# Projecting the context's keys and values of two cross-attentions ahead, inside layer 1's second feed-forward

### What does this kernel compute?

```python
# sublayer 6: 32 experts, each token goes to the one with the highest logit
logits = x @ router_w.T + router_b
e = argmax(logits)                       # out[t] of the expert e of token t
out = relu(relu(x @ w1[e] + b1[e]) @ w2[e] + b2[e])

# sublayer 8 ("keys"): keys and values come from ctx, not from x; 16 heads of width 8
q, k, v = split(x @ q_w.T + q_b), split(ctx @ k_w.T + k_b), split(ctx @ v_w.T + v_b)
out = softmax(where(mask[:, None, None, :] > 0, -inf, q @ k.T / sqrt(8))) @ v

# sublayer 11 ("full"): the same with other weights, a mask per row, an output projection
q, k, v = split(x @ Wq + bq), split(ctx @ Wk + bk), split(ctx @ Wv + bv)
out = (softmax(where(mask, q @ k.T / sqrt(8), -1e9)) @ v) @ Wo + bo
```

### Which lines change?

The keys and values of sublayers 8 and 11 are no longer projected there. Sublayer 6 loads the 16 chunks of `ctx_T`, projects each with four weights (64 products in all), copies the results on ScalarE and stores them in four DRAM tensors `ctx_kv` of 128 x 8192. The first 16 products lie between routing and counting, the other 48 behind the second count and ahead of the first group of slots. Sublayers 8 and 11 load `k_T` and `v_in` instead of `cT_in`; ScalarE still lays out the values in `v_blocks`, now from `v_in`. The loads wait for other events than before, and so do some steps that share a PSUM bank.

```diff
-ODD_WEIGHTS, EVEN_WEIGHTS = 2900, 1540
+ODD_WEIGHTS, EVEN_WEIGHTS = 2900, 2100
...
@@ attention: load_operands(c)
                     if c.shift(-2).exists:
-                        sp.wait_ge(v_ready, done(c.shift(-2), VP))
-                        hold(sp)
+                        if stored is None:
+                            sp.wait_ge(v_ready, done(c.shift(-2), VP))
+                            hold(sp)
+                        else:
+                            sp.wait_ge(q_ready, done(c.shift(-2)))
+                            hold(sp)
+                            sp.wait_ge(v_copied, done(c.shift(-2), 2 * VP))
+                            hold(sp)
+                            sp.wait_ge(spread, done(c.shift(-2), PER))
+                            hold(sp)
...
-                    if cross:
+                    if stored is not None:
+                        for got, m in zip((k_T, v_in), stored):
+                            sp.dma_start(got[:, p, :], m[:, tile_cols(c, CHUNK)]).then_inc(loaded[p], 16)
+                    elif cross:
...
@@ attention: project(c, n)
                     pe.matmul(near[:, :], (wq_s, wqs_s if rope else None)[n][:, :], moving_x(c), start=True, stop=True)\
                         .then_inc(q_ready, 1)
+                    if stored is not None:
+                        return
...
@@ attention: TensorE's body(c)
-                        if 0 <= k - V_AT < VP and c.shift(1).inside(CHUNKS):
+                        if 0 <= k - V_AT < VP and c.shift(1).inside(CHUNKS) and stored is None:
                             project_values(c.shift(1), k - V_AT)
...
@@ attention: copy_values(c, n)
-                    src = far if rope and n == 0 else near
-                    act.wait_ge(v_ready, nth(c, VP, n + 1))
+                    if stored is not None:
+                        src = v_first_chunk if c is first.c else v_in[:, c.u % 2, :]
+                        if c is not first.c:
+                            act.wait_ge(loaded[c.u % 2], operands_landed(c))
+                    else:
+                        src = far if rope and n == 0 else near
+                        act.wait_ge(v_ready, nth(c, VP, n + 1))
...
@@ moe_small
+        KINDS = 2 * len(ahead)
+        PRODUCTS = KINDS * CHUNKS
+        EARLY = min(16, PRODUCTS)
+        kv_bank = (xT_bank, turn_bank)
...
+                def load_ctx(c):
+                    if c >= 4:
+                        sp.wait_ge(kv_ready, KINDS * (c - 3))
+                    sp.dma_start(ctx_in[:, c % 4, :], dram["ctx_T"][:, chunk_cols(c)]).then_inc(ctx_landed[c % 4], 16)
+
+                def store_ctx(n):
+                    c, kind = divmod(n, KINDS)
+                    sp.wait_ge(kv_copied, n + 1)
+                    sp.dma_start(ahead[kind // 2][3][kind % 2][:, chunk_cols(c)], kv_out[:, n % 4, :])\
+                        .then_inc(kv_stored[n % 4], 16)
+                    if kind == KINDS - 1 and c + 4 < CHUNKS:
+                        load_ctx(c + 4)
+
+                for c in range(4 if ahead else 0):
+                    load_ctx(c)
+                for n in range(EARLY):
+                    store_ctx(n)
                 for j in range(3):
                     for g in (0, 2):
                         load_expert(sp, j, g)
+                for n in range(EARLY, PRODUCTS):
+                    store_ctx(n)
                 for j in range(XRING - 1):
                     load_slots(j)
...
+                def project_ctx(n):
+                    c, kind = divmod(n, KINDS)
+                    wk_s, wv_s, _ = projections[kind // 2]
+                    if kind == 0:
+                        pe.wait_ge(ctx_landed[c % 4], 16 * (c // 4 + 1))
+                    if n >= 2:
+                        pe.wait_ge(kv_copied, n - 1)
+                    out = kv_bank[n % 2]
+                    if kind % 2 == 0:
+                        last = pe.matmul(out[:, :], wk_s[:, :], ctx_in[:, c % 4, :], start=True, stop=True)
+                    else:
+                        for m in range(CHUNK // S):
+                            for r in range(2):
+                                last = pe.matmul(out[64 * r:64 * r + 64, 64 * m:64 * m + 64],
+                                                 ctx_in[:, c % 4, S * m:S * m + S], wv_s[:, r, :], start=True, stop=True)
+                    last.then_inc(kv_ready, 1)
+
                 def turn(j):
+                    if j == 0 and ahead:
+                        pe.wait_ge(kv_copied, PRODUCTS)
...
-                for part in range(PARTS):
-                    route(part)
-                    count(part)
+                route(0)
+                for n in range(0, 3 * EARLY // 8):
+                    project_ctx(n)
+                count(0)
+                for n in range(3 * EARLY // 8, 3 * EARLY // 4):
+                    project_ctx(n)
+                route(1)
+                for n in range(3 * EARLY // 4, EARLY):
+                    project_ctx(n)
+                count(1)
+                for n in range(EARLY, PRODUCTS):
+                    project_ctx(n)
...
+                def copy_ctx(n):
+                    kind = n % KINDS
+                    act.wait_ge(kv_ready, n + 1)
+                    if n >= 4:
+                        act.wait_ge(kv_stored[n % 4], 16 * (n // 4))
+                    if kind % 2 == 0:
+                        act.activation(kv_out[:, n % 4, :], kv_bank[n % 2][:, :], ACT.Identity,
+                                       bias=projections[kind // 2][2][:, 0:1]).then_inc(kv_copied, 1)
+                    else:
+                        act.activation(kv_out[:, n % 4, :], kv_bank[n % 2][:, :], ACT.Copy).then_inc(kv_copied, 1)
+
+                for n in range(EARLY):
+                    copy_ctx(n)
                 for j in range(3):
                     for g in (1, 3):
                         load_expert(act, j, g)
+                for n in range(EARLY, PRODUCTS):
+                    copy_ctx(n)
```

More of the change, by code:

```diff
@@ L1272, in attention @@
 def attention(net, final, name, wq, wk, wv, dv=HD, bq=None, bk=None, bv=None, wo=None, bo=None,
-              cross=False, scale=1.0, mask=None, rope=False, lambdas=None):
+              cross=False, scale=1.0, mask=None, rope=False, lambdas=None, stored=None):
     nc, dram = net.nc, net.dram
@@ L1291, in attention @@
     wq_s = sub.load([128, 128], wq)
[L1292 to L1299, removed]
+    if stored is None:
+        wk_s = sub.weight([128, 128])
+        for r, w in enumerate(wk if isinstance(wk, list) else []):
+            sub.loads.append((wk_s[:, :].rearrange("p (k r d) -> p k r d", k=8, r=2)[:, :, r, :], w))
+        if not isinstance(wk, list):
+            sub.loads.append((wk_s[:, :], wk))
+        wv_s = sub.weight([128, 2, 8 * dv])
+        for r, w in enumerate(wv):
+            sub.loads.append((wv_s[:, r, :] if len(w.shape) == 2 else wv_s[:, r, :].rearrange("p (k d) -> p k d", k=8), w))
     column = "(p o) -> p o"
     bq_s = sub.load([128, 1], bq.rearrange(column, o=1)) if bq is not None else None
-    bk_s = sub.load([128, 1], bk.rearrange(column, o=1)) if bk is not None else None
+    bk_s = sub.load([128, 1], bk.rearrange(column, o=1)) if bk is not None and stored is None else None
     wo_s = sub.load([128, 128], wo) if wo is not None else None
@@ L1322, in attention @@
             sub.loads.append((lam_in[:, k, :], v.rearrange("(o n) -> o n", o=1).to_broadcast([128, HD])))
-    cT_first = sub.load([128, CHUNK], dram["ctx_T"][:, chunk_cols(0)]) if cross else net.x_T[:, chunk_cols(0)]
+    if stored is not None:
+        k_first_chunk, v_first_chunk = (sub.load([128, CHUNK], m[:, chunk_cols(0)]) for m in stored)
+    elif cross:
+        cT_first = sub.load([128, CHUNK], dram["ctx_T"][:, chunk_cols(0)])
+    else:
+        cT_first = net.x_T[:, chunk_cols(0)]
     mask_first = None
@@ L1349, in attention @@
         xT_in = sb("xT_in", [128, 2, CHUNK])
-        cT_in = sb("cT_in", [128, 2, CHUNK]) if cross else xT_in
+        cT_in = (sb("cT_in", [128, 2, CHUNK]) if cross else xT_in) if stored is None else None
+        v_in = sb("v_in", [128, 2, CHUNK]) if stored is not None else None
         x_res = sb("x_res", [128, 2, PER, D]) if row is not None else x_in
@@ L1392, in attention @@
         last = Tile(last_chunk(), PER - 1)
-        n_loads = 1 + cross + {"keys": 1, "full": 2}.get(mask, 0)
+        n_loads = 1 + (cross if stored is None else 2) + {"keys": 1, "full": 2}.get(mask, 0)
         QK = 2 if rope else 1
@@ L1471, in project @@
                         if c.shift(-1).exists:
-                            pe.wait_ge(v_copied, done(c.shift(-1), 2 * VP))
+                            if stored is None:
+                                pe.wait_ge(v_copied, done(c.shift(-1), 2 * VP))
+                            else:
+                                pe.wait_ge(q_copied, done(c.shift(-1)))
                         if c.shift(-4 - late).inside(CHUNKS) and not final and not rope:
@@ L1580, in output @@
```

(53 more changed lines are left out.)

### What does the profiler show before the change?

One profiled execution on the slowest core, in us unless ns is written; L12 is line 12 of the kernel. 1 busy time (PEld: TensorE's weight loads), 2 busy tenths in 40 slices (PEclk: granted clock), 3 DMA queues, 4 the chain that ended last, 5 costly groups with the idle time before them and its releaser, 6 DMA issues. The chain is left out here.

```text
span 3328.5 us, 83232 instructions
## 1 busy us (share of the span) xinstructions
PE 2751.5 (83%) x28622; PEld 1955.7 (59%) x28638; DVE 2167.9 (65%) x6016; ACT 1826.2 (55%) x3466; POOL 1816.2 (55%) x1744
## 2 busy tenths in 40 slices
PE   2999967989997999736389989996888779997895
PEld 2999845756654666514256655664444446665895
DVE  3012456568886788652578877776999778886126
ACT  0555446446665666402156657775566777673452
POOL 5751765348887555354655546663133755553625
PEclk9999978999998999855599999997999889997997
DMA  9887720301111211127311112220000011222785
GB/s 331 261 269 236 220 74 18 8 21 40 51 50 39 69 68 66 49 83 195 101 49 55 60 48 88 80 91 29 1 1 1 4 26 59 79 68 72 232 254 167
DMA packets 321560, 308.85 MB, mean 93 GB/s; under 512 B 110950, under 2 KB 244489, under 8 KB 320908
## 3 DMA queue, kind: packets, MB, share of 16 engines
q1 hardware_dynamic: 279644, 255.42, 25.4%
q0 software_dynamic: 16384, 33.59, 3.4%
q10 hardware_dynamic: 25264, 16.40, 1.6%
HBM read 167.28 MB, written 60.69 MB: 68 GB/s over the span
## 5 line engine op out<-in xcount | busy, mean ns | idle before, releaser
L972 DVE TENSOR_TENSOR moe_first_tile_y<-moe_first_out_ps,moe_first_expert_w 128x256 f32<-128x256 f32 x85 | 35.9, 424 | 244.3 <-PE moe_first_out_ps L1106 244.1
L1926 POOL TENSOR_TENSOR causal_k_blocks<-causal_k_T,headmask 128x1024 f32<-128x1024 f32 x64 | 121.3, 1898 | 95.6 <-PE causal_scores L1531 94.1
L1926 POOL TENSOR_TENSOR alibi_k_blocks<-alibi_k_T,headmask 128x1024 f32<-128x1024 f32 x64 | 121.3, 1896 | 91.0 <-PE alibi_scores L1531 90.0
L830 POOL DMA_INDIRECT moe_first_token_y<-slot_y,moe_first_slots x128 | 125.1, 977 | 82.4 <-DMA slot_y<-moe_first_tile_y 44.1
L1106 PEld LDWEIGHTS moe_first_out_ps<-moe_first_expert_w,moe_first_hid 128*128 128x128 f32 x1360 | 164.9, 192 | 4.3
L1926 POOL TENSOR_TENSOR full_k_blocks<-full_k_T,headmask 128x1024 f32<-128x1024 f32 x64 | 120.7, 1897 | 81.7 <-PE full_scores L1531 79.8
L1106 PE MATMUL moe_first_out_ps<-moe_first_expert_w,moe_first_hid 128*128 128x128 f32 x1360 | 165.2, 275 | 0.0
L1180 POOL DMA_INDIRECT slot_x<-x_tok,moe_first_slots x128 | 125.0, 976 | 66.0 <-issue 38.1
L3227 PE MATMUL L_ffn_experts<-weights_odd,x_T 128*128 128x512 f32 x256 | 137.8, 621 | 14.9 <-ACT L_ffn_expert_out L3327 13.8
L1926 POOL TENSOR_TENSOR keys_k_blocks<-keys_k_T,headmask 128x1024 f32<-128x1024 f32 x64 | 120.9, 1899 | 43.7 <-PE keys_scores L1531 42.6
L3150 DVE SCALAR_TENSOR_TENSOR L_ffn_combined<-L_ffn_expert_out,L_ffn_mix,L_ffn_combined 128x128 f32<-128x128 f32 x448 | 139.1, 373 | 4.0
(11 more groups left out here) (641 smaller groups left out, 8973.7 us busy)
## 6 DMA issues: line engine op xcount, KB each, us to landing
moe_first_expert_w<-in_L_attn_experts SPq DMA_DIRECT2D x85, 578.0 KB
moe_last_expert_w<-in_L_ffn_experts SPq DMA_DIRECT2D x53, 578.0 KB
moe_first_tile_x<-slot_x SPq DMA_DIRECT2D x85, 128.0 KB, 5.1
slot_y<-moe_first_tile_y SPq DMA_DIRECT2D x85, 128.0 KB
slot_x<-blank ACTq DMA_DIRECT2D x2, 4992.0 KB, 41.6
L_ffn_tile_x<-slot_x SPq DMA_DIRECT2D x32, 256.0 KB
slot_y<-L_ffn_tile_y SPq DMA_DIRECT2D x32, 256.0 KB, 2.7
moe_last_tile_x<-slot_x SPq DMA_DIRECT2D x53, 128.0 KB, 4.0
```

Of the source, the lines that this page charges most:

```text
L830: pool.indirect_dma_start(y_in[:, p, k, r, :], None, slot_y[part][0:NTS[part] * SLOT_TILE, :], bass.IndirectOffsetOnAxis(slots[:, part, r, ...
L972: dve.tensor_tensor(y_out[:, q, :, :], out_bank[j % 2][:, 0:SLOT_TILE].rearrange("p (s d) -> p s d", s=SPAN), over(wall[:, j % RING, 2 * F ...
L1926: pool.tensor_tensor(k_blocks[:, t.p, :, :], keys.to_broadcast([128, 8, TILE]), lanes.to_broadcast([128, 8, TILE]), ALU.mult).then_inc(spr ...
```

### What were the times without the change?

| | |
|---|---|
| device time, median of 3 (lowest, highest) | 3336.2 us (3333.21, 3336.74) |
| the profiled execution's own time | 3330.84 us |
| its span | 3328.5 us |
| mean granted TensorE clock | 0.919 |
| TensorE matmul busy | 2751.5 us, 83% |
| TensorE weight load busy | 1955.7 us, 59% |
| VectorE busy | 2167.9 us, 65% |
| ScalarE busy | 1826.2 us, 55% |
| GpSimd busy | 1816.2 us, 55% |
| moved by DMA | 308.85 MB |

### Did it help?

Change in run time: +0.22%.

The changed kernel takes 3343.51 us (median of 15, 3338.71 to 3350.57) against 3336.74 us (15 runs, 3332.88 to 3340.99): a ratio of 1.0022 with a 95% interval of 1.0015 to 1.003. It is 0.22% slower.

What follows compares the result with a forecast made beforehand. Both cross-attentions were taken as bound by TensorE, with VectorE the next limit. 66 us saved there, less some 37 us of cost in layer 1's second feed-forward, left net 29 us: 3308 us, 8 times in 10 between 3282 and 3345.

Steps and rivals of the forecast that it cites:

- the second count: In layer 1's second feed-forward: six products ahead of the first count push the chain back 5 us, ending this near 1451.
- The cost, foreseen: In layer 1's second feed-forward: 48 products take 58 us, the first turn of slots comes near 1515, 37 us late.
- The named way to the other side: Late products take 2.1 us each (lower clock or store waits), 101 us in all; cost about 80 us, time 3350; slower 0.18.
- 66 us saved: Both cross-attentions: 30 us saved in each stage by removing projections from TensorE, plus 3 us in each for the first chunk.
- the first chunk: In each of the two cross-attentions: it no longer waits for cold projections, saving 3 us in each stage.
- a cap from busy times: Both cross-attentions: VectorE is the next limit at about 15 us a chunk of some 17, so 30 us count per stage.

### Why was the prediction right or wrong?

The forecast was 3308 us, faster by 0.9%; the kernel took 3343.5 us against 3336.7, 0.22% slower. The direction was wrong, through one term: what the two attentions would save.

- **The cost, foreseen.** The forecast said that the 48 products ahead of the first turn of slots take 1.2 us each at the full clock and delay the stage by 37 us, which nothing behind makes up. They took 1.14 us at a granted clock of 0.99, and with the products made and stored but both attentions projecting for themselves as before the kernel was 30.4 us slower than before. The mechanism is right, and the size 7 us too high: the second count ended 2 us earlier than assumed, the products took 55 us in place of 58, and the first turn followed the last of them by 4.8 us in place of 6.
- **The named way to the other side did not happen.** Products at the lower clock, 2.1 us each, were the risk; the 48 late products ran at the upper level, 2.4 GHz, one value product taking 1.15 us.
- **The step that failed: "66 us saved".** The forecast took 2.2 us of projections a chunk from TensorE, capped the gain at 30 us a stage by VectorE's busy time, and added 3 us a stage for the first chunk. The attentions gave 23.6 us in the timed runs (11 and 10 us in the trace). The first chunk gave nothing: from the first query product to the first maxima it took 8.3 us before and 9.4 after in the keys-masked attention, 8.0 and 8.0 in the full one, because GpSimd's clearing, mask and key spreading ended last there and TensorE, idle meanwhile, then made the first scores at its lower clock (1.95 in place of 1.05 us). In the loop, a cap from busy times looks at each engine alone, as if its instructions kept their lengths and could stand anywhere. Neither held.
- **Keys-masked attention: the freed time became waits for GpSimd and ScalarE.** The value products had run while GpSimd worked through layer norm, mask (1.94 us) and key spreading. Without them TensorE waited 18.1 us for the spread keys, where it had waited 0.5. With the mask made a tile earlier that wait vanished and another took its place, up to 2.3 us at a time for ScalarE's 3.0 us block of values copy and layer norm. The clock fell to 0.93, the same matmuls took 13 us more, and the kernel took 3353.2 us. Only with the block broken up as well (the copy of the values a tile earlier) did the stretch fall from 267 to 254 us, 24 us under the 278 of before.
- **Full attention: the freed time was eaten by a collision of VectorE and GpSimd.** The shift in timing moved VectorE's normalising operations onto GpSimd's instructions. The same 56 operations took 42.8 in place of 16.7 us; each of the 26 long ones started inside a GpSimd instruction, and one of 0.33 us lasted 1.93 until a key spreading ended. Moving them by some 2 us within VectorE's own order, with no work removed, gave back 18.7 us of it, shortened the stretch by 14 us and the kernel by 12 us, to 3331.6 us. The Trainium skill ("SBUF — State Buffer", the section on who interferes with whom) gives the reason: VectorE and GpSimd share a pair of ports, `tensor_scalar` can take it in a two-port mode, and whoever comes second is blocked for the whole instruction. The trace agrees in the order and the length: the operation of 1.93 us starts at 2880.26 us, just behind a key spreading of 1.90 us that starts at 2880.21. Which mode the operations ran in no trace here shows.
- **The main cause of the measured outcome**: a cost of 30 us that is paid in full, against savings of 24 us where 66 were forecast, because the order of GpSimd's and ScalarE's instructions and the collision of VectorE with GpSimd set the pace as soon as TensorE was relieved. With three orders changed (the mask and the copy of the values a tile earlier, the normalising operations some 2 us away) the kernel took 3317.5 us, ratio 0.9941 (0.9924 to 0.9957). The savings were then 24 and 26 us by the trace, 50 in all. The moves of the mask and of the normalising operations in the kernel without the change were worth nothing (3338.4 us, ratio 1.0001), so these orders mattered only once TensorE was relieved; the third move was not tried there.
- **What stays open.** 50 us are still short of 66: TensorE then waited 17.5 us for the turned probabilities in the keys-masked attention, and what would bring that out was not tried. It was not shown why ScalarE's block by itself, with GpSimd's wait left in, costs 4 to 6 us. Nor was another place for the products tried: behind the first turn of slots TensorE was busy only 105 of 202 us, so the 30 us of cost need not be the least.

### What carries over to other kernels?

When work is taken from the busiest engine of a pipelined loop, look at what the other engines did in its shadow: go through one chunk of the timeline and ask, for each place where work is removed, which instruction of another engine would have ended last there. Check VectorE's `tensor_scalar` operations for GpSimd instructions that will now run beside them; a collision shows in the trace as a longer instruction, not as idle time. Work moved into an idle stretch is free only if nothing waits at its end; here 55 us of products in front of the first turn cost 30 us, since only the rest lay in idle time.

### What did the runs show of the hardware?

- A VectorE `tensor_scalar` operation rose from 0.33 to 1.93 us in length when it started just behind a GpSimd instruction of 1.90 us. In a stage of 280 us such collisions made 26 us, and the 30 operations that met no GpSimd instruction kept their length.
- A wait of 2.0 us inside a loop in which TensorE is otherwise nearly always busy was followed by work at the lower clock, with a group of transposes at 1.09 in place of 0.66 us; this happened behind ten of thirteen waits of 2.0 to 2.3 us. Waits of 1.3 to 1.8 us in the changed kernel cost less: slow transposes followed one of them, and the clock of that stage stayed at 0.98. The longest wait alone does not tell it: two waits of 0.9 and 0.8 us, 0.6 us of work apart, were also followed by slow scores.
